# Re-planned engine queues of a one-layer decoder kernel, with two long VectorE steps cut into single ones

## The chip, the cores and the metric

One Trainium2 chip, all 8 cores. Each core runs the same program on its own two of the 16 sequences; no core waits for another. The time is device microseconds of the slowest core for one execution, and the median over executions is the number of a kernel.

## What is computed

A decoder layer on x (16 sequences, 128 tokens, 256 features), float32, in three blocks, each added to its input and followed by a LayerNorm without weights:

```
q, k, v = x @ w_aq, x @ w_ak, x @ w_av          # 16 heads of 128
p = softmax(rope(q) rope(k)^T / 128 + causal mask)
x = layernorm(x + (p v) @ w_ao)
kv = ctx (x) ctx                                 # 16 groups of 8 x 8 products, per token
y  = causal convolution of kv with ssm_kernel, + kv * D
x = layernorm(x + sum over i of y[i, j] * x[i])
shared = (silu(x @ sg) * (x @ su)) @ sd
experts: top 2 of 8 by x @ router, weight sigmoid(logit); silu(gate) * up, down
x = layernorm(x + shared + experts)
```

## The kernel before, in words

Every product that needs float32 accuracy is made of three products of halves: a weight is loaded raw (`load`, SyncE's queue), rounded to its high part (`set_hi`, a cast on ScalarE L730 or VectorE L911), and the rest is subtracted into its low part (`set_lo`, VectorE L916 or GpSimd L1238). Only `q0a` and `k0a`, the first pair of heads, are used raw.

The five engines each run one list of steps, written out by hand at the end of their block. A step waits on the semaphores that its helper names, and then issues its one or few instructions; within a list the order is fixed, so a step that waits holds everything behind it.

- Heads go in four groups of four. `project_qk(n)` (L393 to 395) makes the queries or keys of two heads for both sequences. VectorE rotates them in three steps, `cross(n)` L924, `scale(n)` L929, `rotate(n)` L938. There are two PSUM banks for them, so `project_qk(n)` waits for `rotate(n - 2)`.
- A unit is four heads of one sequence; there are eight, in the order `UNITS`. For unit i: `scores(i)` L423 (TensorE), `mask_max(i)` L950 (VectorE), `exp(i)` L746 (ScalarE), `invert(i)` L956 (VectorE), `normalise_probs(i)` L1243 (GpSimd), `turn_probs(i)` L434 (TensorE), `copy_probs(i)` L755 (ScalarE), `mix(i)` L446 (TensorE), `set_o_hi(i)` L762 (ScalarE), `set_o_lo(i)` L960 (VectorE), `out_proj_hi(i)` L467 and `out_proj_lo(i)` L475 (TensorE). `scores(4)` waits for `rotate(15)`.
- The convolution is six steps `convolve(s)` L489 of up to three groups. Each needs its Toeplitz blocks loaded (`load_toe`), the skip weight D added on their diagonal (`add_skip`, L967, all in SBUF) and `make_kv` (GpSimd, L1252 and L1255). The ring `toe` holds eight groups, so `load_toe(2)` waits for `convolve(0)`, and `load_toe(3)` for `convolve(1)` and `convolve(2)`.
- Then, per sequence b: the moments, GpSimd's power for the reciprocal deviation (`set_rstd`, L1262), `normalise_x1`, `turn_x1`, `make_terms` and, for b = 0, `add_terms` (L1016 to 1023), `normalise_x2`, `turn_x2`, the gate and up products of the shared and the eight experts (`shared_gate_up`, `gate_up`, L539 to 543), the choice of experts (`choose`, L1037 to 1042, `set_probs`, L1048 and L1051), `silu`, `set_h`, `turn_h`, and the down products `add_down_hi` L599 and `add_down_lo` L605.

Before anything is loaded TensorE multiplies zeros (`wake`, L370), 11 products.

Of the kernel before, what the change touches and what calls it, by code (L numbers as in the profile page):

```python
# [136 lines left out]
def program(nc, d, out):  # L137
# [135 lines left out]
    with block:  # L273
        @block.sync
        def _(sp):
# [80 lines left out]
        def _(pe):  # L356
# [278 lines left out]
            project_qk(12)
            convolve(0)
            scores(3)
            project_qk(13)
            mix(1)
            project_qk(14)  # L640
# [1 line left out]
            out_proj_hi(1)
            turn_probs(2)
            project_qk(15)
            convolve(1)
# [2 lines left out]
            mix(2)
            scores(4)
            convolve(2)  # L650
            scores(5)
# [724 lines left out]
```

## Time and profile before

| | |
|---|---|
| median of the 3 runs shown | 120.8 us (120.78 to 131.47) |
| the profiled execution's own time | 120.26 us |
| its span, first to last instruction, core 4 (the slowest) | 118.5 us |
| spans of the 8 cores | 117.7 to 118.5 us |
| mean granted TensorE clock, core 4 | 0.989 |
| TensorE busy in the span | 108.5 us, 92% |
| VectorE, ScalarE, GpSimd busy | 92.9, 59.9, 53.9 us |
| bytes read from HBM | 15.29 MB |

The span is what the profile shows; 1.8 us of the execution lie around it. "Busy" counts an instruction from its start to its end. Matmuls overlap, so a TensorE that reads as busy can still have a step that starts late; how late is seen from the distance of the starts. VectorE and ScalarE hand over at about 0.08 us before the end of the instruction before.

### The profile page before, as it was taken

Reading aid. Unit: us, or ns where it says so; the run is one execution under the profiler, and the core shown is the slowest. Engines: PE = TensorE matmul, PEld = TensorE weight load, DVE = VectorE, ACT = ScalarE, POOL = GpSimd, SP = SyncE. Lnnn points to the kernel's source line nnn. Section 1 sums busy time; section 2 is a strip of 40 time slices with the busy share of each in tenths; the row PEclk is TensorE's granted clock in tenths of the full one; section 3 lists DMA queues with packets and bytes.
Section 4 is the critical chain, followed back from the end, with each engine's and each line's share of the span. In section 5 each row is a group of like instructions: output and inputs, shape, how many; then the busy total and the mean of one; then the engine's idle time right before and its main releaser. Section 6 shows DMA issues by size and latency. Waiting matters only on the chain.

```text
span 118.5 us, 2286 instructions; the slowest of 8 cores (117.7 to 118.5 us)
## 1 busy us (share of the span) xinstructions
PE 108.5 (92%) x812; PEld 98.2 (83%) x812; DVE 92.9 (78%) x237; ACT 59.9 (51%) x159; POOL 53.9 (45%) x43
## 2 busy tenths in 40 slices
PE   6979899999999999999999999989999599999930
PEld 6957788999889999989998999977787379889820
DVE  0229978899799999999999986999369978744381
ACT  4203671597423897553997883838320515471300
POOL 1001779989899590759030304830979210000030
PEclk9999999999999999999999999999999999999995
DMA  3899988999999936995670000000000000000002
GB/s 96 198 303 313 303 282 210 265 291 290 277 279 285 326 134 204 256 267 169 216 220 7 0 0 0 6 3 0 0 0 0 0 0 0 6 0 0 0 3 89
DMA packets 7626, 15.69 MB, mean 132 GB/s; under 512 B 576, under 2 KB 4416, under 8 KB 7616
## 3 DMA queue, kind: packets, MB, share of 16 engines
q1 hardware_dynamic: 7616, 15.55, 44.6%
q8 instruction: 6, 0.10, 0.4%
q14 instruction: 4, 0.03, 0.1%
HBM read 15.29 MB, written 0.26 MB: 131 GB/s over the span
## 4 chain that ended last, share of the span: by engine, by line
PE 54%; DVE 25%; DMA 6%; issue 5%; ACT 3%; POOL 2%; SPq 2%; POOLq 1%; DVEq 0%; ACTq 0%
DMA wq_raw<-in_q0b 6%; PE bank L423 6%; PE bank L446 4%; PE bank L393 4%; DVE crossed L924 4%; DVE bank L929 3%; PE bank L467 3%; PE bank L599 3%; PE bank L395 3%; PE bank L394 3%; PE bank L489 3%; DVE rot L938 3%; DVE toe L967 3%; PE bank L543 2%; PE bank L539 2%
## 5 line engine op out<-in xcount | busy, mean ns | idle before, releaser
L1243 POOL TENSOR_TENSOR prob<-prob,rinv 128x512 f32<-128x512 f32 x8 | 8.4, 1046 | 13.9 <-DVE rinv L956 13.9
L1238 POOL TENSOR_TENSOR wq_lo<-wq_raw,wq_hi 128x1024 fp32r<-128x1024 f32 (+1 forms) x4 | 8.5, 2124 | 12.8 <-ACT wq_hi L730 12.8
L746 ACT ACTIVATE prob<-prob,nmax 128x128 f32<-128x128 f32 x32 | 12.5, 396 | 3.5 <-DVE nmax L950 3.5
L924 DVE TENSOR_TENSOR crossed<-bank,tables 128x512 f32<-128x512 f32 x16 | 10.9, 682 | 1.8 <-PE bank L395 1.8
L929 DVE TENSOR_TENSOR bank<-bank,tables 128x512 f32<-128x512 f32 x16 | 11.1, 695 | 0.3
L938 DVE TENSOR_TENSOR rot<-bank,crossed 128x512 f32<-128x512 f32 x16 | 10.9, 689 | 0.4
L1262 POOL TENSOR_TENSOR rstd_x<-var_x,half_neg 128x1 f32<-128x1 f32 x4 | 2.2, 551 | 16.5 <-DVE var_x L985 16.5
L467 PE MATMUL bank<-wo_both,oT_hi 128*128 128x256 f32 x64 | 9.3, 287 | 0.2 <-issue 0.2
L446 PE MATMUL bank<-probT,v 128*128 128x128 f32 x64 | 8.8, 281 | 0.6 <-ACT probT L755 0.4
L423 PE MATMUL bank<-rot 64*128 64x128 f32 x128 | 9.3, 285 | 0.0
L1238 POOL TENSOR_TENSOR wk_lo<-wk_raw,wk_hi 128x1024 fp32r<-128x1024 f32 (+1 forms) x4 | 8.5, 2136 | 1.3 <-ACT wk_hi L730 1.3
L730 ACT CAST wq_hi<-wq_raw 128x1024 fp32r<-128x1024 f32 (+1 forms) x4 | 3.8, 943 | 10.5 <-DMA wq_raw<-in_q0b 6.1
L809 ACT ACTIVATE gate<-bank,probs 128x128 f32<-128x128 f32 x16 | 4.9, 369 | 8.2 <-DVE probs L1051 5.1
L446 PEld LDWEIGHTS bank<-probT,v 128*128 128x128 f32 x64 | 7.8, 191 | 1.3 <-ACT probT L755 0.6
L1262 POOL TENSOR_TENSOR rstd_out<-var_out,half_neg 128x1 f32<-128x1 f32 x2 | 1.2, 598 | 16.7 <-DVE var_out L985 16.7
L393 PE MATMUL bank<-xT_hi,wq_hi 128*128 128x256 f32 x28 | 8.3, 298 | 0.4 <-POOL wq_lo L1238 0.4
L393 PE MATMUL bank<-xT_hi,wk_hi 128*128 128x256 f32 x28 | 8.4, 300 | 0.2 <-DVE rot L938 0.2
L423 PEld LDWEIGHTS bank<-rot 64*128 64x128 f32 x128 | 7.8, 187 | 0.9
L467 PEld LDWEIGHTS bank<-wo_both,oT_hi 128*128 128x128 f32 x64 | 8.1, 188 | 0.4 <-issue 0.4
L950 DVE CUSTOM_DVE_ANT_0 prob<-bank,consts 128x128 f32<-128x128 f32 x32 | 7.3, 285 | 0.8 <-PE bank L423 0.8
L395 PE MATMUL bank<-xT_lo,wk_hi 128*128 128x256 f32 x28 | 7.9, 283 | 0.0
L394 PE MATMUL bank<-xT_hi,wk_lo 128*128 128x256 f32 x28 | 7.9, 283 | 0.0
(135 smaller groups left out, 337.6 us busy)
## 6 DMA issues: line engine op xcount, KB each, us to landing
wv_raw<-in_v SPq DMA_DIRECT2D x4, 512.0 KB, 6.8
wo_raw<-in_o SPq DMA_DIRECT2D x4, 512.0 KB, 10.2
gu_raw<-in_g SPq DMA_DIRECT2D x4, 512.0 KB, 9.7
wq_raw<-in_q SPq DMA_DIRECT2D x3, 512.0 KB, 6.0
wk_raw<-in_k SPq DMA_DIRECT2D x3, 512.0 KB, 8.4
toe<-in_toe SPq DMA_DIRECT2D x2, 640.0 KB, 7.6
toe<-in_toe SPq DMA_DIRECT2D x2, 384.0 KB, 7.5
down_raw<-in_d SPq DMA_DIRECT2D x1, 640.0 KB, 9.2
```

Source lines behind the costliest of these rows:

```text
L393: nc.tensor.matmul(to, hi[:, k], x_hi[:, k], start=k == 0, stop=False)
L394: nc.tensor.matmul(to, lo[:, k], x_hi[:, k], start=False, stop=False)
L395: mm = nc.tensor.matmul(to, hi[:, k], x_lo[:, k], start=False, stop=k == BLK - 1)
L423: mm = nc.tensor.matmul(to, q, k, start=half == 0, stop=half == 1)
L446: mm = nc.tensor.matmul(ps_o[:, at], v[hg % RING][b][:, at], probT[i % 2][:, at], start=True, stop=True)
L467: nc.tensor.matmul(ps_r[b], oT[i % 2][0][:, j * P:(j + 1) * P], both[:, j, a], start=False, stop=False, skip_group_check=True)
L746: e = nc.scalar.activation(prob[i % 2][:, j], prob[i % 2][:, j], ACT.Exp, bias=nmax[i % 2][:, j:j + 1], scale=-1.0, accum_out=rsum[i % 2][ ...
L924: nc.vector.tensor_tensor(to, at, sines.unsqueeze(2).to_broadcast([P, 2, LOCAL, SEQ]), ALU.mult).then_inc(cross_set, 1)
L929: nc.vector.tensor_tensor(at, at, cos.unsqueeze(1).to_broadcast([P, 2 * LOCAL, SEQ]), ALU.mult).then_inc(scaled, 1)
L938: nc.vector.tensor_tensor(to, at, crossed[n % 2][:, ::-1], ALU.add).then_inc(rotated, 1)
L1238: nc.gpsimd.tensor_tensor(lo, raw, hi.bitcast(F32), ALU.subtract).then_inc(parts_set[name], 1)
L1243: nc.gpsimd.tensor_tensor(p, p, r, ALU.mult).then_inc(normed, 1)
```

## The change

- SyncE's loads in a new order: `xT`, `v0`, `q0a`, `k0a` at the start in place of `q0a`, `xT`, `v0`, `k0a`; `v1`, `ctx`, `k3`, `g3` and others elsewhere; `d1` and `d0` last.
- `wake`: 15 products in place of 11.
- The high part of `v0` is made on ScalarE instead of VectorE, the low part of `v1` on GpSimd instead of VectorE; the high part of `g1`, `d0`, `d1` on ScalarE instead of VectorE, that of `q3` on VectorE instead of ScalarE, the low part of `g2`, `o1`, `o2` on VectorE instead of GpSimd, that of `v3`, `g0` on GpSimd instead of VectorE.
- `project_v` waits for the low part of `xT` too.
- `add_skip` works on one group and is called 16 times (TensorE waits for as many as the step has groups); `add_terms`, `choose` and `set_probs` are cut into `add_terms(0)` to `(3)`, `choose` + `float_choice`, and `set_chosen(b, 0)`, `set_chosen(b, 1)` + `set_probs`. The instructions are the same.
- The lists of TensorE, ScalarE, VectorE and GpSimd are in a new order. In the lists below the calls of one line of the diff stand on one line, parted by semicolons.

```diff
-WAKE_PRODUCTS = 11
+WAKE_PRODUCTS = 15
...
 def project_v(hg, b):
...
+                    pe.wait_ge(xT_lo_set, 1)
...
 def convolve(s):
...
-                pe.wait_ge(toe_set[s], 1)
+                pe.wait_ge(toe_set[s], len(groups))
...
+            def add_skip(g):
...
+                nc.vector.scalar_tensor_tensor(out=diagonal, in0=ident, scalar=skip[:, g:g + 1], in1=diagonal,
+                                               op0=ALU.mult, op1=ALU.add).then_inc(toe_set[step_of(g)], 1)
...
+            def add_terms(step):
...
+                dve.wait_ge(term_set[0], 4 + step)
...
+            def float_choice(b):
+                dve.wait_ge(at_set, b + 1)
+                nc.vector.tensor_copy(top_atf[b], top_at[b][:, 0:TOPK]).then_inc(atf_set, 1)
...
+            def set_chosen(b, k):
...
+            def set_probs(b):
+                dve.wait_ge(chosen, TOPK * (b + 1))
...
@@ the list of @block.sync @@
-load("q0a")
 load_xT(); load("v0")
+load("q0a")
 load("k0a"); load_tables(); load("q0b"); load("k0b")
+load("q1"); load_consts(); load("k1")
 load("v1")
+load("o0")
-load("q1")
+load("q2"); load("v2"); load("g2")
-load("k1")
+load("k2")
-load_consts()
 load_ctx()
-load("v2")
+load_toe(0); load_toe(1)
-load("q2")
+load("q3")
-load("k2")
+load("o2"); load("g1"); load("k3"); load("v3"); load_toe(2)
-load("o0")
+load("o1")
 load("g0")
+load_x()
-load("o1"); load_toe(0); load("q3")
+load("g3")
-load("g2"); load("k3"); load("g1"); load("o2")
 load("gs")
-load_toe(1)
+load_toe(3)
-load_toe(2)
+load("o3"); load("d1")
 load("d0")
-load("v3"); load("d1"); load("g3"); load("o3"); load_x(); load_toe(3)
 store(0); store(1)
@@ the list of @block.tensor @@
 wake(); project_qk(0); project_qk(1); project_v(0, 0); project_qk(2)
+project_qk(3)
 project_v(0, 1)
-project_qk(3); project_v(1, 0)
 put_x(); project_qk(4); scores(0); project_qk(5)
+project_qk(6)
 scores(1)
+project_v(1, 0)
-project_qk(6)
+project_qk(7); turn_probs(0); project_qk(8)
 project_v(2, 0)
-project_qk(7); project_v(2, 1); project_qk(8)
 scores(2); project_qk(9)
+mix(0); project_v(2, 1); project_qk(10)
 project_v(1, 1)
-turn_probs(0); project_qk(10); mix(0)
 project_qk(11)
+convolve(0)
 turn_probs(1)
+project_qk(12); scores(3); mix(1); project_qk(13); project_qk(14); turn_probs(2); convolve(1); project_qk(15)
+out_proj_hi(1); convolve(2)
 out_proj_hi(0)
-project_qk(12); convolve(0); scores(3)
+scores(4)
-project_qk(13); mix(1); project_qk(14)
 out_proj_lo(0)
+mix(2); project_v(3, 0); scores(5)
-out_proj_hi(1); turn_probs(2); project_qk(15); convolve(1)
 out_proj_lo(1); turn_probs(3)
+out_proj_hi(2)
-mix(2); scores(4); convolve(2); scores(5)
 mix(3)
-out_proj_hi(2)
+turn_probs(4)
 scores(6)
-project_v(3, 0); turn_probs(4)
 out_proj_lo(2)
+convolve(3); turn_probs(5); mix(4); scores(7)
 out_proj_hi(3)
+out_proj_hi(4)
-mix(4); convolve(3)
 out_proj_lo(3)
-out_proj_hi(4); turn_probs(5)
 out_proj_lo(4); convolve(4)
-scores(7)
 mix(5)
+turn_probs(6)
 convolve(5); turn_x1(0)
-turn_probs(6)
 out_proj_hi(5)
+mix(6); turn_probs(7); project_v(3, 1); out_proj_hi(6); mix(7)
 out_proj_lo(5)
-mix(6); project_v(3, 1); turn_probs(7); out_proj_hi(6)
 turn_u()
-mix(7)
 out_proj_lo(6); out_proj_hi(7)
+out_proj_lo(7)
 turn_x2(0)
-out_proj_lo(7)
 shared_gate_up(0); gate_up(0, 0)
-gate_up(0, 1)
 turn_x1(1); put_x1()
+gate_up(0, 1); add_rows(0)
 gate_up(0, 2)
-add_rows(0)
 add_rows(1); turn_h(0, 0); gate_up(0, 3); add_down_hi(0, 0)
+turn_x2(1)
 put_x2()
-turn_x2(1)
 add_down_lo(0, 0)
+shared_gate_up(1)
 turn_h(0, 1)
-shared_gate_up(1); turn_h(0, 2)
 gate_up(1, 0); gate_up(1, 1); gate_up(1, 2)
+turn_h(0, 2); gate_up(1, 3)
 turn_h(1, 0)
-gate_up(1, 3)
 add_down_hi(0, 1)
+add_down_hi(1, 0); add_down_lo(0, 1); turn_h(1, 1); add_down_hi(0, 2); add_down_lo(1, 0); add_down_lo(0, 2)
+add_down_hi(1, 1)
 gate_up(1, 4)
-add_down_hi(1, 0); turn_h(1, 1); add_down_lo(0, 1)
 turn_h(1, 2)
-add_down_lo(1, 0); add_down_hi(0, 2); add_down_hi(1, 1); add_down_lo(0, 2)
 add_down_lo(1, 1)
+add_down_hi(1, 2)
 turn_h(1, 3)
-add_down_hi(1, 2)
 add_down_lo(1, 2); add_down_hi(1, 3); add_down_lo(1, 3)
@@ the list of @block.scalar @@
+set_hi("v0")
 set_xT_hi(); set_hi("q0b"); set_hi("k0b")
+set_hi("q1")
 copy_v(0, 0)
+set_hi("k1")
 set_hi("v1")
-set_hi("q1")
+set_hi("q2")
 copy_v(0, 1)
-set_hi("k1")
+exp(0)
 set_hi("v2")
-exp(0)
 copy_v(1, 0)
-set_hi("q2")
+set_hi("o0")
 set_hi("k2")
+copy_probs(0); exp(1); set_hi("g2")
 copy_v(2, 0)
-exp(1); set_hi("o0")
 copy_v(2, 1)
-set_hi("q3"); copy_probs(0)
 set_o_hi(0); copy_v(1, 1); set_hi("k3"); exp(2)
+copy_probs(1); copy_y(0); set_o_hi(1); set_hi("g1"); set_hi("o2"); exp(3); set_hi("v3"); copy_probs(2); copy_y(1)
+copy_y(2)
 set_hi("g0")
-copy_probs(1)
+set_hi("gs"); set_o_hi(2)
 set_hi("o1")
-copy_y(0); set_hi("o2"); set_o_hi(1); exp(3)
+exp(4)
-copy_probs(2); set_hi("gs")
 copy_probs(3)
-copy_y(1); set_o_hi(2); set_hi("v3"); exp(4); set_hi("o3"); copy_y(2); set_o_hi(3)
 exp(5); copy_v(3, 0)
+set_o_hi(3)
 copy_probs(4); exp(6)
+set_hi("o3")
 set_o_hi(4)
+copy_probs(5)
 copy_y(3)
+exp(7)
-set_hi("g2"); copy_probs(5)
 copy_y(4); set_o_hi(5); copy_y(5)
-exp(7)
 copy_probs(6); set_o_hi(6)
+set_hi("d0"); copy_probs(7)
 copy_v(3, 1)
-copy_probs(7)
+set_o_hi(7)
 warm()
-set_o_hi(7)
 set_x2T_hi(0)
+set_hi("d1")
 shared_silu(0); squash(0); silu(0, 0); silu(0, 1); silu(0, 2); set_hT_hi(0, 0)
+set_x2T_hi(1)
 silu(0, 3)
-set_x2T_hi(1); set_hT_hi(0, 1)
 shared_silu(1); squash(1); silu(1, 0); silu(1, 1)
+set_hT_hi(0, 1); silu(1, 2)
 set_hT_hi(0, 2)
-silu(1, 2)
+silu(1, 3)
 set_hT_hi(1, 0)
-silu(1, 3)
+set_hT_hi(1, 1)
 silu(1, 4)
-set_hT_hi(1, 1)
 set_hT_hi(1, 2); set_hT_hi(1, 3)
@@ the list of @block.vector @@
 set_zeros()
+set_lo("v0")
 set_xT_lo()
-set_hi("v0"); set_lo("v0")
 cross(0); scale(0); rotate(0); cross(1); scale(1); rotate(1)
-set_lo("v1")
 cross(2); scale(2); cross(3); rotate(2); scale(3); rotate(3); cross(4)
-mask_max(0)
 scale(4); rotate(4)
+mask_max(0)
 cross(5)
-mask_max(1)
 scale(5); rotate(5); cross(6)
+invert(0)
 scale(6); rotate(6); cross(7); scale(7)
+mask_max(1)
 rotate(7)
-invert(0)
 cross(8)
-invert(1)
+add_skip(1)
 scale(8)
-rotate(8)
 add_skip(0); cross(9)
+rotate(8); add_skip(2); add_skip(5); set_hi("q3"); invert(1)
 scale(9); rotate(9); cross(10)
+set_o_lo(0); mask_max(2)
 scale(10); rotate(10)
-mask_max(2)
 cross(11); scale(11); rotate(11)
-set_hi("g1")
 cross(12)
-set_o_lo(0)
+invert(2); add_skip(3); add_skip(4)
 scale(12); rotate(12)
+mask_max(3)
-add_skip(1); invert(2)
 cross(13)
-mask_max(3)
+add_skip(6)
 scale(13); cross(14); rotate(13)
+scale(14); add_skip(7); add_skip(8)
 set_o_lo(1)
-add_skip(2)
+cross(15); rotate(14); scale(15); rotate(15)
 invert(3)
-scale(14); cross(15); scale(15); rotate(14); rotate(15); set_lo("g0")
+set_lo("g2"); add_skip(10)
 mask_max(4)
+set_lo("o2")
 set_o_lo(2)
+add_skip(9)
-set_lo("v3")
+set_lo("o1"); add_skip(11); add_skip(14)
 invert(4)
+add_skip(15)
 mask_max(5)
-set_hi("g3"); set_lo("o3")
+set_lo("g1")
-set_o_lo(3); set_hi("d0"); add_skip(3)
 invert(5); mask_max(6)
+set_o_lo(3)
-add_skip(5)
+add_skip(13)
-set_hi("d1")
+set_hi("g3"); invert(6)
-add_skip(4)
+add_skip(12); set_lo("gs"); set_lo("o3"); mask_max(7)
 set_o_lo(4)
-set_lo("g1"); invert(6); set_lo("gs")
 add_x(); moments_of("x1", 0, x1[0]); normalise_x1(0)
-mask_max(7)
+invert(7)
 set_o_lo(5); make_terms(0, 0)
-invert(7)
 make_terms(0, 1)
-add_terms()
+add_terms(0)
 set_o_lo(6)
+add_terms(1); add_terms(2); add_terms(3)
 moments_of("x2", 0, ps_n[0][:, DIM:])
+set_o_lo(7)
 normalise_x2(0)
-set_o_lo(7)
+moments_of("x1", 1, ps_r[1])
 set_x2T_lo(0)
-moments_of("x1", 1, ps_r[1])
 normalise_x1(1); choose(0)
+float_choice(0); make_terms(1, 0); set_chosen(0, 0); set_chosen(0, 1)
 set_shared_h(0); set_probs(0)
-make_terms(1, 0)
 make_terms(1, 1); set_h(0, 0); set_h(0, 1); moments_of("x2", 1, ps_n[1][:, DIM:]); normalise_x2(1); set_hT_lo(0, 0)
 set_h(0, 2)
+set_x2T_lo(1)
 set_h(0, 3)
-set_x2T_lo(1)
 choose(1)
+float_choice(1); set_chosen(1, 0); set_chosen(1, 1); set_probs(1)
 set_shared_h(1)
-set_probs(1); set_hT_lo(0, 1)
 set_h(1, 0); set_h(1, 1)
+set_hT_lo(0, 1); set_hT_lo(0, 2)
 set_hT_lo(1, 0); set_h(1, 2); set_h(1, 3)
-set_hT_lo(0, 2)
 set_hT_lo(1, 1)
+add_x2(); moments_of("out", 0, o_tok[0])
 set_h(1, 4); set_hT_lo(1, 2)
-add_x2()
+normalise_out(0)
 set_hT_lo(1, 3)
-moments_of("out", 0, o_tok[0])
 moments_of("out", 1, ps_d[1])
-normalise_out(0)
 normalise_out(1)
@@ the list of @block.gpsimd @@
 nc.gpsimd.memset(half_neg, -0.5).then_inc(const_set, 1); set_lo("q0b"); set_lo("k0b"); set_lo("q1"); set_lo("k1")
+set_lo("v1"); set_lo("q2"); normalise_probs(0); set_lo("v2"); set_lo("k2")
 make_kv(0)
-set_lo("v2")
 make_kv(1)
-set_lo("q2")
+set_lo("q3")
-set_lo("k2"); normalise_probs(0)
+normalise_probs(1)
 set_lo("o0")
+set_lo("k3"); normalise_probs(2)
 make_kv(2)
-normalise_probs(1); set_lo("q3")
+set_lo("v3")
-set_lo("k3")
 make_kv(3)
-normalise_probs(2); set_lo("o1")
 normalise_probs(3)
-set_lo("o2")
 normalise_probs(4); normalise_probs(5)
+normalise_probs(6); set_lo("g3")
 set_rstd("x1", 0)
-normalise_probs(6)
+normalise_probs(7); set_lo("g0"); set_rstd("x2", 0)
 set_lo("d0")
-normalise_probs(7)
+set_rstd("x1", 1)
-set_rstd("x2", 0)
+set_rstd("x2", 1)
 set_lo("d1")
-set_rstd("x1", 1); set_lo("g2"); set_lo("g3"); set_rstd("x2", 1)
 set_rstd("out", 0); set_rstd("out", 1)
```

## Rows read from the trace of the kernel before

**Rows 1.** Windows: stretch, length, busy PE, PEld, DVE, ACT, POOL (instructions), clock, DMA.

```profile
12.90:51.20 38.30, 38.05 (x313) 35.45 (x313) 35.44 (x84) 24.25 (x58) 31.09 (x21) 1.00 0.89 259
...
51.20:85.98 34.78, 33.84 (x292) 31.45 (x293) 30.68 (x85) 22.81 (x68) 13.66 (x11) 1.00 0.22 70
...
85.98:97.67 11.69, 10.28 (x56) 7.89 (x56) 10.00 (x24) 2.82 (x10) 6.16 (x5) 1.00 0.00 0
...
97.67:113.50 15.83, 15.63 (x110) 14.29 (x108) 9.23 (x31) 6.61 (x20) 0.05 (x1) 1.00 0.01 2
```

**Rows 2.** Timeline of the opening, TensorE and VectorE: start, duration, engine, line, [idle before].

```profile
5.91 2.26 PE L391 MATMUL bank<-xT_raw,wq_raw 128*128 128x256 f32 x8
...
8.10 0.69 DVE L911 CAST wv_hi<-wv_raw 128x1024 fp32r<-128x1024 f32 x1 [2.72 <-DMA wv_raw<-in_v]
...
9.17 1.96 PE L391 MATMUL bank<-xT_raw,wk_raw 128*128 128x256 f32 x8 [1.00 <-DMA wk_raw<-in_k0a]
...
12.90 0.36 PE L393 MATMUL bank<-xT_hi,wq_hi 128*128 128x256 f32 x1 [0.37 <-POOL wq_lo L1238]
```

**Rows 3.** Timeline of GpSimd and VectorE, instructions that lie over each other, and free ones.

```profile
32.08 2.40 POOL L1238 TENSOR_TENSOR wo_both<-wo_raw,wo_both 128x1024 fp32r<-128x1024 f32 x1
...
33.65 2.36 DVE L967 SCALAR_TENSOR_TENSOR toe<-consts,toe 128x128 f32<-128x128 f32 x3
...
34.44 1.09 POOL L1252 TENSOR_TENSOR kv<-ctx 128x512 f32<-128x512 f32 x1
...
46.95 0.87 DVE L967 SCALAR_TENSOR_TENSOR toe<-consts,toe 128x128 f32<-128x128 f32 x3
...
53.67 2.37 POOL L1238 TENSOR_TENSOR wo_both<-wo_raw,wo_both 128x1024 fp32r<-128x1024 f32 x1
...
55.60 1.51 DVE L916 TENSOR_TENSOR gu_lo<-gu_raw,gu_hi 128x1024 fp32r<-128x1024 f32 x1
...
58.82 1.22 DVE L916 TENSOR_TENSOR wv_lo<-wv_raw,wv_hi 128x1024 fp32r<-128x1024 f32 x1
```

**Rows 4.** Timeline of the choice of experts, both sequences, VectorE and GpSimd.

```profile
87.70 4.73 POOL L1238 TENSOR_TENSOR gu_lo<-gu_raw,gu_hi 128x1024 fp32r<-128x1024 f32 x2
...
88.78 1.34 DVE L1042 CAST top_atf<-top_at 128x2 f32<-128x2 uint32 x1
...
90.23 2.41 DVE L1048 TENSOR_SCALAR chosen<-consts,top_atf,sig 128x8 f32<-128x8 f32 x2
...
102.10 0.48 DVE L1048 TENSOR_SCALAR chosen<-consts,top_atf,sig 128x8 f32<-128x8 f32 x2
```

**Rows 5.** The list of waits: who waited for whom, us in all, times, longest.

```profile
ACT gate L809 <- DVE probs L1051: 5.1, 2, 4.1
```

**Rows 6.** Timeline, VectorE and ScalarE, from a mask to the next low part.

```profile
48.40 0.28 DVE L950 CUSTOM_DVE_ANT_0 prob<-bank,consts 128x128 f32<-128x128 f32 x1
...
51.04 0.68 DVE L960 TENSOR_TENSOR oT_lo<-bank,oT_hi 128x512 fp32r<-128x512 f32 x1
...
56.98 1.09 ACT L730 CAST wv_hi<-wv_raw 128x1024 fp32r<-128x1024 f32 x1
```

**Rows 7.** The page's costliest groups, exponentials and scores: busy in all, mean ns of one.

```profile
L746 ACT ACTIVATE prob<-prob,nmax 128x128 f32<-128x128 f32 x32 | 12.5, 396 | 3.5 <-DVE nmax L950 3.5
...
L423 PE MATMUL bank<-rot 64*128 64x128 f32 x128 | 9.3, 285 | 0.0
```

**Rows 8.** Timeline of TensorE between two output projections and around a transpose.

```profile
64.73 0.72 PE L475 MATMUL bank<-wo_both,oT_lo 128*128 128x256 f32 x4
...
68.46 0.72 PE L475 MATMUL bank<-wo_both,oT_lo 128*128 128x256 f32 x4
...
69.97 0.60 PE L434 MATMUL bank<-consts,prob 128*128 128x128 f32 x4
```

**Rows 9.** Timeline of the end, TensorE and VectorE.

```profile
113.34 0.38 PE L605 MATMUL bank<-down_both,hT_lo 128*128 128x256 f32 x1
...
114.01 0.42 DVE L980 BATCH_NORM_STATS2 stats_out<-bank 128x6 f32<-128x256 f32 x1
```

More of the change, by code:

```diff
@@ L76, with step_of @@
 ALL_Y = max(copied(f"y{s}") for s in range(len(CONV)))
+def step_of(group):
+    return next(s for s, groups in enumerate(CONV) if group in groups)
 def g_bank(b, i):
@@ L612, in _ @@
             project_qk(2)
+            project_qk(3)
             project_v(0, 1)
-            project_qk(3)
-            project_v(1, 0)
             put_x()
@@ L619, in _ @@
             project_qk(5)
+            project_qk(6)
             scores(1)
-            project_qk(6)
+            project_v(1, 0)
+            project_qk(7)
+            turn_probs(0)
+            project_qk(8)
             project_v(2, 0)
-            project_qk(7)
-            project_v(2, 1)
-            project_qk(8)
             scores(2)
             project_qk(9)
+            mix(0)
+            project_v(2, 1)
+            project_qk(10)
             project_v(1, 1)
-            turn_probs(0)
@@ L630, in _ @@
-            project_qk(10)
-            mix(0)
             project_qk(11)
+            convolve(0)
             turn_probs(1)
-            out_proj_hi(0)
[L635 to L640, printed above, removed]
+            project_qk(12)
+            scores(3)
+            mix(1)
+            project_qk(13)
+            project_qk(14)
+            turn_probs(2)
+            convolve(1)
+            project_qk(15)
@@ L641, in _ @@
+            out_proj_hi(1)
+            convolve(2)
+            out_proj_hi(0)
+            scores(4)
             out_proj_lo(0)
[L642 to L645, printed above, removed]
+            mix(2)
+            project_v(3, 0)
+            scores(5)
             out_proj_lo(1)
             turn_probs(3)
[L648 to L651, printed above, removed]
+            out_proj_hi(2)
             mix(3)
-            out_proj_hi(2)
+            turn_probs(4)
@@ L654, in _ @@
             scores(6)
-            project_v(3, 0)
-            turn_probs(4)
             out_proj_lo(2)
+            convolve(3)
+            turn_probs(5)
+            mix(4)
+            scores(7)
             out_proj_hi(3)
-            mix(4)
-            convolve(3)
+            out_proj_hi(4)
             out_proj_lo(3)
-            out_proj_hi(4)
-            turn_probs(5)
             out_proj_lo(4)
             convolve(4)
-            scores(7)
             mix(5)
+            turn_probs(6)
@@ L1097, in _ @@
             set_zeros()
+            set_lo("v0")
             set_xT_lo()
-            set_hi("v0")
-            set_lo("v0")
             cross(0)
@@ L1126, in _ @@
             scale(7)
+            mask_max(1)
             rotate(7)
-            invert(0)
             cross(8)
-            invert(1)
+            add_skip(1)
             scale(8)
-            rotate(8)
             add_skip(0)
             cross(9)
+            rotate(8)
+            add_skip(2)
+            add_skip(5)
+            set_hi("q3")
+            invert(1)
             scale(9)
@@ L1137, in _ @@
             cross(10)
+            set_o_lo(0)
+            mask_max(2)
             scale(10)
             rotate(10)
-            mask_max(2)
             cross(11)
@@ L1143, in _ @@
             rotate(11)
-            set_hi("g1")
             cross(12)
-            set_o_lo(0)
+            invert(2)
+            add_skip(3)
+            add_skip(4)
             scale(12)
             rotate(12)
-            add_skip(1)
-            invert(2)
+            mask_max(3)
             cross(13)
-            mask_max(3)
+            add_skip(6)
             scale(13)
@@ L1155, in _ @@
             rotate(13)
+            scale(14)
+            add_skip(7)
+            add_skip(8)
             set_o_lo(1)
-            add_skip(2)
+            cross(15)
+            rotate(14)
+            scale(15)
+            rotate(15)
             invert(3)
-            scale(14)
-            cross(15)
-            scale(15)
-            rotate(14)
-            rotate(15)
-            set_lo("g0")
+            set_lo("g2")
+            add_skip(10)
             mask_max(4)
+            set_lo("o2")
             set_o_lo(2)
-            set_lo("v3")
+            add_skip(9)
+            set_lo("o1")
+            add_skip(11)
+            add_skip(14)
             invert(4)
+            add_skip(15)
             mask_max(5)
-            set_hi("g3")
-            set_lo("o3")
-            set_o_lo(3)
-            set_hi("d0")
-            add_skip(3)
+            set_lo("g1")
             invert(5)
             mask_max(6)
-            add_skip(5)
-            set_hi("d1")
-            add_skip(4)
+            set_o_lo(3)
+            add_skip(13)
+            set_hi("g3")
+            invert(6)
+            add_skip(12)
+            set_lo("gs")
+            set_lo("o3")
+            mask_max(7)
             set_o_lo(4)
-            set_lo("g1")
-            invert(6)
-            set_lo("gs")
             add_x()
```

169 lines of the change are left out of this document (87 added, 82 removed).

## The prediction

> **What bounds the kernel now.** I read the windows first. From 12.90 to 85.98 us TensorE is hardly ever without work: 38.05 of 38.30 and 33.84 of 34.78 us [rows 1]. In the next stretch it has 10.28 of 11.69, and after it 15.63 of 15.83. VectorE is the second engine: 35.44 of 38.30 us in the stretch of the projections, because 16 rotations of three steps go through it. GpSimd has 31.09 there, then only 13.66 of 34.78. So the order of the lists can win only what TensorE stands still for. Up to the first projection made of halves that is 1.0 us for `k0a` and 0.4 us before 12.90 [rows 2]; later 0.25 + 0.94 + 1.41 + 0.20 = 2.8 us of windows in which it is idle [rows 1]. Behind the late idle time stands a wait of ScalarE for the experts' weights: 5.1 us in two waits, 4.1 the longer [rows 5].
>
> Next I read what VectorE and GpSimd do to each other. The three `add_skip` of the first convolution take 2.36 us at 33.65, and 0.87 at 46.95 [rows 3]. Over the first lie GpSimd's 2.40 us at 32.08 and 1.09 at 34.44. In the choice of the first sequence the cast of two numbers takes 1.34 us and the two products of eight numbers 2.41, against 0.48 for these two in the second sequence [rows 4]; GpSimd runs two low parts, 4.73 us from 87.70. The cast ends at 90.1, halfway through these, and the products at 92.6, just behind their end at 92.4. So a VectorE instruction on SBUF waits for the GpSimd instruction that is running, and one that has waited longer goes first. A low part on VectorE, which reads two SBUF tiles, shows it once and weakly: 1.51 us at 55.60 against 1.22 at 58.82, with GpSimd's 2.37 from 53.67, which ends 0.4 us after its start [rows 3].
>
> The page *SBUF — State Buffer* of the Trainium skill, section "two separate sides", says that VectorE and GpSimd share one pair of ports, that an instruction holds it to its end, and that a VectorE instruction with two SBUF inputs contends too. By that rule low parts wait like the rest, and the trace agrees as far as the 0.3 us go; by a rule for copies alone they would not, and the sum would be the one of the first rival.
>
> **The start.** Bytes ahead decide. `v0` was third and landed at 8.10 (1.0 MB with what is ahead of it) [rows 2]; now `q0a` is third, with the same bytes, so the first projection starts at 8.1 instead of 5.91. It takes 1.6 to 1.9 us (8 matmuls, 2.26 with the overlap). `k0a` is fourth as before, landed at 9.17, and is no longer waited for: second projection at 9.8, values at 11.4, and the third projection at 13.0, where `q0b` let it start at 12.90. Cost 0.1 us, from nothing to +0.5 if `q0a` lands late. The eleven old products were over by 5.91, so one takes at most 5.91 / 11 = 0.54 us, and the four added ones end by 5.91 + 2.15 = 8.06: the load hides them. I take 0; were `q0a` there at 6, they would cost up to 2.1. `v0`'s high part on ScalarE is ready by 8, before anything asks for it.
>
> **The projections.** TensorE's work is the same in all, only its order differs. VectorE loses the low part of `v1` (1.22). The `add_skip` of one group are now 0.3 us each, and they meet GpSimd again: I lay the new list along the old durations and find 0.9 us lost for `add_skip(1)`, 0.6 for `(0)` and 0.9 for `(4)`, against 2.36 - 0.87 = 1.5 for the old three and some for the old cast of `g1`. The last of the 16 projections then starts within 0.3 us of the old distance to the work done. I count 0 here (-0.5 to +0.7).
>
> **The early block.** `set_hi("v3")` now stands behind `exp(3)` on ScalarE, and `set_lo("v3")` is GpSimd's. Both follow `mask_max(3)`. From the start of that mask: 0.9 for itself, 1.56 for the exponentials (12.5 us / 8 [rows 7]), 1.09 for the high part [rows 6], and 0.1 for the hand-overs: GpSimd starts at +3.65. On VectorE follow `cross(13)`, `add_skip(6)`, `scale(13)`, `cross(14)`, `rotate(13)`, `scale(14)`: A full step comes every 0.6 us (0.68 less the 0.08 of hand-over), and the mask with three of them took 51.04 - 48.40 = 2.64 [rows 6], so 0.84 without; here it is 0.84 + 5 x 0.6 + 0.3 = 4.1. So `add_skip(7)` comes 0.4 us after GpSimd has begun 2.4 us of work, and `add_skip(8)` then waits for `make_kv(3)`, 1.09. VectorE loses 2.8 us, `convolve(2)` stands right behind `project_qk(15)` and `out_proj_hi(1)`, 1.4 us too early, and `scores(4)` waits 0.7 more for `rotate(15)`. Price 2.1 us. The margin is 0.4 us, so it can pass: then 0.
>
> **The late block.** GpSimd now has `normalise_probs(6)` and then `set_lo("g3")`, and VectorE has, right behind `invert(6)`, `add_skip(12)`, `set_lo("gs")`, `set_lo("o3")`. `out_proj_hi(4)` needs the last of these. From the end of `scores(6)`: 0.9 mask, 1.56 exponentials with ScalarE half a microsecond behind, 0.2: `invert(6)` ends at +3.4. Unblocked, 0.3 + 0.6 + 1.22 bring `o3` at +5.6. Blocked, it is behind 1.04 of probabilities, 0.6 of `gs`, 2.40 of `g3`: +8.8. TensorE arrives at `out_proj_hi(4)` after one low and one high output projection, a mix and a convolution (68.46 - 64.73 = 3.73), four transposes (0.35, next start after 69.97) and the scores (1.16): +5.3 [rows 7, 8]. It stands 3.5 us instead of 0.3: price 3.2 us, bounds 0 and 3.6.
>
> **The choice.** After the reciprocal deviation of `x1` for the second sequence GpSimd has nothing on until the next one, since `g2`, `g3` are elsewhere and `d1` is behind. The cast loses 1.34 - 0.17 (I take the smallest VectorE instruction in the place) = 1.2 us and the products 2.41 - 0.48 = 1.9. `probs` comes 3.1 us earlier. Against it: `set_lo("d0")`, 2.4 us, now stands ahead of that deviation and delays it by 0.9; ScalarE's `d1`, a wide cast, delays the first gate by 0.3, which nobody feels. TensorE used 11.69 us from the first shared gate to the first down product, 1.4 us of it idle and some in late starts, and starts the stretch 1 us sooner after the second norm because the last output projections are done: gain 2.1 us, between 1.0 and 2.8.
>
> **The end.** The second sequence's moments waited for the first's: TensorE's last matmul ends at 113.72, they begin at 114.01 [rows 9]; now the first's are done before. With the shorter GpSimd power that is 0.4 us. `gate_up(1, 4)` comes later, and what is behind it (1.4 us of matmuls) no longer covers its path over silu, `h`, transpose and halves: +0.4. Together 0. `normalise_out(0)` ahead of `set_hT_lo(1, 3)` finds its power ready. `d0` and `d1` are loaded last but land some 10 us before use.
>
> **Sum.** Without blocks: 0.1 + 0 - 2.1 + 0 = -2.0 on a profiled execution of 120.3 us (span 118.5 and 1.8 around it). The median shown is 120.8, so 118.8. With the early block 120.9, with the late one 122.0, with both 124.1. A measurement of this kernel can tell about 2% from no change, which is 118.4 to 123.2.
>
> **The cases.** *Forecast, one of the two blocks bites, 43%.* The late one is the likelier: it has no 0.4 us margin, but rests on one weak row. 121.6 us, own range 120.4 to 122.6. *First rival, no block, 27%:* low parts don't wait, and ScalarE is later than I think. For it: the single 0.3 us. Against: all sixteen `add_skip` are exposed. 118.8, and 117.3 if TensorE's other late starts go too. *Second rival, both blocks, 28%, slower than before:* VectorE is then the bound between 50 and 76 us, at the two places named; 124.1. It decides from `add_skip(7)` starting after `set_lo("v3")` and `set_lo("o3")` ending later than 5.3 us behind `scores(6)`. *Third, 2%:* the choice gains nothing, since `x1` of the second sequence comes later than its products did: 123 and more.
>
> Faster by over 2%: the no-block case when it gives 0.4 us more, 18%. Within 2%: its rest and the forecast, 54%. Slower by over 2%: most of both blocks and the third, 28%. Range for 8 in 10: 117.9 to 124.3.
>
> **What would show it.** `add_skip(7)` of more than 1.5 us with GpSimd's L1238 for `wv_lo` over it, and a TensorE idle before the third convolution (early block). `wo_both` on VectorE of over 2.5 us and a TensorE gap of 3 us before an L467 near 70 us (late block). L1042 at 0.17 and L1048 at 0.5 us for both sequences, and ScalarE's wait for `probs` down from 5.1 to some 2 us (the choice). TensorE's L391 starting at 8.1. I am wrong if low parts run at 1.22 us under GpSimd's, or if VectorE waits for a load in the middle, `q3` above all, which lands just when its cast is due.

## The result, and the profile after

The changed kernel is slower: 1.038 times the time of the kernel before, 95% interval 1.031 to 1.046. On the median of before, 120.8 us, that is 120.8 x 1.038 = 125.4 us. In most executions of the changed kernel, and in some executions of every other kernel, one or both dies ran at a lower clock for most of the program; the comparison leaves these out, "undisturbed" below means executions, or cores, without that, and where a kernel has no such execution the spans of its undisturbed cores are compared. The profiled execution is undisturbed and took 125.05 us; over all executions the undisturbed cores of the changed kernel took 119.7 to 125.9 us, median 121.8. The list of the profiled execution's cores, span and mean granted TensorE clock:

```profile
core 0: 120.7 us, clock 0.988
core 1: 121.3 us, clock 0.979
core 2: 120.2 us, clock 0.991
core 3: 122.2 us, clock 0.975
core 4: 120.2 us, clock 0.991
core 5: 122.1 us, clock 0.975
core 6: 122.1 us, clock 0.975
core 7: 123.0 us, clock 0.968
```

Before, the slowest core took 118.5 us. Three cores take 120.2 to 120.7 us and five 121.3 to 123.0, and those five have the lower clock. So there are two differences: about 2 us on every core, and here up to 2.8 more on some. Core by core, from the third projection to the first shared gate, cores 0, 2 and 4 take 77.80 to 77.87 us, cores 1, 3, 5 and 6 take 79.17 to 79.27, and core 7 takes 81.13. The windows of core 4, which kept its clock, then of cores 3 and 7, which did not (columns as in rows 1; cut at the third projection, `project_qk(15)`, the first shared gate, the first down product, and the end of TensorE):

```profile
12.47:49.69 37.22, 37.22 (x305) 34.46 (x305) 33.06 (x84) 23.92 (x57) 29.56 (x19) 1.00 0.88 260
49.69:90.33 40.64, 35.69 (x301) 32.58 (x301) 35.95 (x86) 24.25 (x71) 17.80 (x13) 1.00 0.23 66
90.33:99.66 9.33, 9.33 (x55) 8.09 (x56) 6.39 (x22) 3.94 (x11) 1.75 (x4) 1.00 0.01 2
99.66:115.69 16.03, 15.60 (x110) 14.34 (x108) 10.52 (x34) 6.38 (x20) 3.48 (x3) 1.00 0.00 1
...
50.16:92.30 42.14, 37.19 (x302) 34.06 (x301) 35.95 (x86) 24.26 (x71) 17.78 (x13) 0.96 0.24 70
75.20:78.60 3.40, 3.40 (x16) 3.40 (x17) 1.35 (x9) 1.65 (x8) 0.00 (x0) 0.50 0.00 0
...
49.82:93.10 43.28, 38.28 (x301) 35.20 (x301) 35.98 (x86) 24.24 (x71) 17.78 (x13) 0.92 0.22 62
74.03:80.86 6.83, 6.04 (x28) 6.04 (x28) 3.37 (x14) 1.65 (x8) 0.28 (x1) 0.50 0.00 1
```

Against [rows 1], which is core 4 too: from the third projection to the first shared gate 37.22 + 40.64 = 77.86 us where it was 85.98 - 12.90 = 73.08 (take the two stretches together, since the new list moves work from one into the other); from there to the first down product 9.33 where it was 11.69; the opening 12.47 where it was 12.90, the last down products 0.2 more, and what is behind them 0.5 less. Sum: 4.8 - 2.4 - 0.4 + 0.2 - 0.5 = +1.7, and the spans are 120.2 and 118.5.

The 4.8 us stand at two places. The timelines of core 7 show them; each place has its rows of VectorE (DVE) first, then GpSimd (POOL), then TensorE (PE). The first place is around `add_skip(7)` and `(8)`, the second around `set_lo("o3")`:

```profile
50.28 3.42 DVE L975 SCALAR_TENSOR_TENSOR toe<-consts,toe 128x128 f32<-128x128 f32 x2
...
50.09 2.41 POOL L1262 TENSOR_TENSOR wv_lo<-wv_raw,wv_hi 128x1024 fp32r<-128x1024 f32 x1 [3.98 <-ACT wv_hi L735]
52.44 1.11 POOL L1276 TENSOR_TENSOR kv<-ctx 128x512 f32<-128x512 f32 x1
...
53.80 0.48 PE L494 MATMUL bank<-kv,toe 128*128 128x144 f32 x2 [1.34 <-issue]
...
56.88 1.16 PE L428 MATMUL bank<-rot 64*128 64x128 f32 x16 [0.49 <-DVE rot L946]
...
69.91 1.55 DVE L924 TENSOR_TENSOR gus_lo<-gus_raw,gus_hi 128x528 fp32r<-128x528 f32 x1
71.38 3.38 DVE L924 TENSOR_TENSOR wo_both<-wo_raw,wo_both 128x1024 fp32r<-128x1024 f32 x1
...
69.82 1.07 POOL L1267 TENSOR_TENSOR prob<-prob,rinv 128x512 f32<-128x512 f32 x1 [2.07 <-DVE rinv L964]
70.86 2.83 POOL L1262 TENSOR_TENSOR gu_lo<-gu_raw,gu_hi 128x1024 fp32r<-128x1024 f32 x1
...
71.11 1.21 PE L472 MATMUL bank<-wo_both,oT_hi 128*128 128x256 f32 x8
74.82 2.07 PE L472 MATMUL bank<-wo_both,oT_hi 128*128 128x256 f32 x8 [2.50 <-DVE wo_both L924]
76.69 1.91 PE L480 MATMUL bank<-wo_both,oT_lo 128*128 128x256 f32 x8
```

The two `add_skip` take 3.42 us, where free ones take 0.3 each, and end as `v3`'s low part and then `make_kv(3)` end. `set_lo("o3")` takes 3.38 us, where the low part in [rows 3] took 1.22: it waits until `g3`'s low part is done (73.69) and then needs its 1.1. TensorE stands still for 1.34 and 0.49 us behind the first, and for 2.50 us behind the second. Then see the eight matmuls of L472: 1.21 us at 71.11, and 2.07 us at 74.82, with the granted clock at 0.50 from 74.03 on. Two lines of the list of waits (who waited for whom, us in all, times, longest); the first wait is new, the second is the one of [rows 5], down from 5.1:

```profile
PE bank L472 <- DVE wo_both L924: 2.5, 1, 2.5
...
ACT gate L814 <- DVE probs L1059: 3.5, 2, 2.5
```

And the choice of experts on core 7, which answers to [rows 4], with the reciprocal deviation that now stands behind `d0`'s low part:

```profile
95.37 0.17 DVE L1049 CAST top_atf<-top_at 128x2 f32<-128x2 uint32 x1
...
97.14 0.48 DVE L1054 TENSOR_SCALAR chosen<-consts,top_atf,sig 128x8 f32<-128x8 f32 x2
...
91.44 2.38 POOL L1262 TENSOR_TENSOR down_both<-down_raw,down_both 128x1024 fp32r<-128x1024 f32 x1
93.78 0.55 POOL L1286 TENSOR_TENSOR rstd_x<-var_x,half_neg 128x1 f32<-128x1 f32 x1
```

### The profile page after: what moved, and what is told of

Same layout as the page of the kernel before. It is cut to its first block, busy times and chain, and to the rows that moved or that the text cites. A ratio compares the mean times of both kernels' runs of the same rounds, so it can differ in the third digit from the quotient of the medians.

```text
span 123.0 us, 2321 instructions; the slowest of 8 cores (120.2 to 123.0 us)
## 1 busy us (share of the span) xinstructions
PE 111.7 (91%) x820; PEld 102.0 (83%) x820; DVE 92.9 (76%) x234; ACT 62.6 (51%) x162; POOL 54.8 (45%) x43
## 4 chain that ended last, share of the span: by engine, by line
PE 68%; DVE 15%; issue 7%; DMA 4%; ACT 2%; SPq 1%; POOLq 0%; POOL 0%; DVEq 0%
PE bank L428 5%; PE bank L472 5%; PE bank L397 5%; PE bank L451 5%; DMA wq_raw<-in_q0a 4%; PE bank L398 4%; PE bank L399 4%; PE bank L480 4%; PE bank L544 3%; PE bank L362 3%; DVE toe L975 3%; PE bank L548 3%; PE bank L545 3%; PE bank L364 3%; PE bank L395 3%
## 5 line engine op out<-in xcount | busy, mean ns | idle before, releaser
L1267 POOL TENSOR_TENSOR prob<-prob,rinv 128x512 f32<-128x512 f32 x8 | 9.3, 1160 | 12.6 <-DVE rinv L964 12.5
L472 PE MATMUL bank<-wo_both,oT_hi 128*128 128x256 f32 x64 | 10.3, 307 | 2.5 <-DVE wo_both L924 2.5
L472 PEld LDWEIGHTS bank<-wo_both,oT_hi 128*128 128x128 f32 x64 | 8.9, 205 | 3.3 <-DVE wo_both L924 2.7
L975 DVE SCALAR_TENSOR_TENSOR toe<-consts,toe 128x128 f32<-128x128 f32 x16 | 10.6, 681 | 0.0
L494 PE MATMUL bank<-kv,toe 128*128 128x144 f32 x32 | 8.0, 337 | 1.3 <-issue 1.3
L1262 POOL TENSOR_TENSOR wv_lo<-wv_raw,wv_hi 128x1024 fp32r<-128x1024 f32 x3 | 7.2, 2407 | 4.0 <-ACT wv_hi L735 4.0
L767 ACT CAST oT_hi<-bank 128x512 fp32r<-128x512 f32 x8 | 4.7, 585 | 7.3 <-PE bank L451 5.3
```

The costliest lines, as they stand in the source:

```text
L472: nc.tensor.matmul(ps_r[b], oT[i % 2][0][:, j * P:(j + 1) * P], both[:, j, a], start=False, stop=False, skip_group_check=True)
L975: nc.vector.scalar_tensor_tensor(out=diagonal, in0=ident, scalar=skip[:, g:g + 1], in1=diagonal, op0=ALU.mult, op1=ALU.add).then_inc(toe_s ...
L1262: nc.gpsimd.tensor_tensor(lo, raw, hi.bitcast(F32), ALU.subtract).then_inc(parts_set[name], 1)
L1267: nc.gpsimd.tensor_tensor(p, p, r, ALU.mult).then_inc(normed, 1)
```

## The experiments

The first four ran on one chip, the next four on another, the ninth on a third. Beside them the kernel before had undisturbed cores with a median span of 118.2, 118.2 and 118.3 us, and its undisturbed executions took 120.3 to 121.5 us.

**1. `g3`'s low part made short.** GpSimd makes one column of it; the product takes the high part a second time, so the output lacks that correction.

```
# set_lo, GpSimd
+ if name in ("g3",): hi, lo, raw = (w[:, 0:1, 0:1] for w in (hi, lo, raw))
# gate_up
+ if name in ("3",): lo = hi
```

> The changed kernel, but GpSimd subtracts the low part of g3 in one column only, and the second product of gate_up on g3 takes the high part again; all else, the order too, is as it was. Theory (VectorE's set_lo(o3) waits for GpSimd's g3, which took 2.83 us over it, and TensorE's idle time behind it lets the clock fall on some cores): set_lo(o3) falls from 3.38 to 1.2 us, the idle time before out_proj_hi(4) from 2.7 to some 0.5 us, no core shows half clock in the middle, spans 117.5 to 118.5 us in place of 120.2 to 123.0, time about 120. Rival (o3 is late for itself, by its load or by exp(6) and the cast ahead of it, and GpSimd merely lies beside it): set_lo(o3) ends within 0.5 us of where it did, time 124 to 125.

Measured: 20 undisturbed cores, 117.4 to 119.1 us, median 118.2. On core 4 `set_lo("o3")` takes its own time, and the stretch to the first shared gate is 38.46 us where core 4 of the changed kernel had 40.64. The granted clock is 1.00 from 70 to 85 us on all six undisturbed cores of the profiled execution, and the mean clock of the twenty is 0.986 and more. Timeline of VectorE on core 4:

```profile
71.21 1.21 DVE L926 TENSOR_TENSOR wo_both<-wo_raw,wo_both 128x1024 fp32r<-128x1024 f32 x1
```

And the window of that stretch:

```profile
49.65:88.11 38.46, 35.63 (x301) 32.53 (x301) 33.80 (x86) 24.24 (x71) 15.63 (x13) 1.00 0.23 68
```

So the late wait costs 2.2 us on a core that keeps its clock, and the fall of the clock goes with it.

**2. `v3`'s low part made short**, in the same way; the values of the last four heads lack the correction.

```
+ if name in ("v3",): hi, lo, raw = (w[:, 0:1, 0:1] for w in (hi, lo, raw))
# project_v
+ if hg == 3: lo = hi
```

> The changed kernel, but GpSimd subtracts the low part of v3 in one column only, and project_v(3, b) takes the high part again. Theory: add_skip(7) and add_skip(8) take 0.34 us each in place of 2.37 and 1.12 (make_kv(3) may still hold one of them for up to 1.1), convolve(2) and scores(4) start 2 us earlier, and the late block with its clock stays: time 122.5 to 123.5. Rival (VectorE was behind anyway, or the gain is eaten by the later wait for o3): time within 0.7 us of the changed kernel's.

Measured: one undisturbed execution, 122.7 us; 26 undisturbed cores, 118.0 to 121.2, median 119.8; 20 of them have a mean clock under 0.985, so the fall of the clock stays. Windows of core 2, whose clock stayed, and core 3, whose clock did not:

```profile
49.46:88.13 38.67, 35.41 (x301) 32.48 (x301) 34.01 (x86) 24.23 (x71) 15.53 (x13) 1.00 0.20 66
...
50.47:90.56 40.09, 36.80 (x301) 33.92 (x301) 34.04 (x86) 24.26 (x71) 15.52 (x13) 0.96 0.22 71
73.80:77.20 3.40, 3.40 (x18) 3.40 (x18) 1.10 (x7) 1.65 (x8) 0.00 (x0) 0.50 0.00 0
```

The two `add_skip` on core 2, in the timeline of VectorE, which took 3.42 us in the changed kernel (the 1.47 us left are a wait for `make_kv(3)`):

```profile
49.92 1.47 DVE L977 SCALAR_TENSOR_TENSOR toe<-consts,toe 128x128 f32<-128x128 f32 x2
```

The early wait is worth 40.64 - 38.67 = 2.0 us. Both cores still wait for `o3`; 3.4 us at a granted clock of 0.50 cost core 3 40.09 - 38.67 = 1.4 us more. Core 3 of the changed kernel shows the same, 42.14 - 40.64 = 1.5, and core 7, with 6.8 us at that level, 43.28 - 40.64 = 2.6.

**3. The idle time filled.** Everything waits as in the changed kernel, but TensorE gets 11 products of the identity with itself between `out_proj_hi(3)` and `out_proj_hi(4)`.

```
  out_proj_hi(3)
+ fill()                      # 11 matmuls into ps_y, after y3 is copied
  out_proj_hi(4)
```

> The changed kernel with 11 more products of ident on ident between out_proj_hi(3) and out_proj_hi(4), where TensorE is idle for 2.7 us. They add about 2.5 us of work and nothing that anyone waits for. Theory (the clock falls on some cores because of that idle time, and costs them 2 to 2.8 us): no core shows half clock between 70 and 85 us, all spans 120.2 to 121 us, time 122.3 to 123. Rival (the fall is not tied to that idle time, or the products delay the projections): time at 125 or above, half clock still on some cores.

Measured: one undisturbed execution, 122.74 us, cores 119.8 to 120.9; all 32 undisturbed cores lie between 119.4 and 120.9, with mean clocks of 0.987 and more. Core 7, timeline of TensorE:

```profile
72.41 2.72 PE L501 MATMUL bank<-consts 128*128 128x128 f32 x22
74.93 1.23 PE L472 MATMUL bank<-wo_both,oT_hi 128*128 128x256 f32 x8
```

And the window in which the clock had fallen:

```profile
74.00:82.00 8.00, 8.00 (x71) 7.97 (x70) 5.67 (x19) 4.16 (x16) 2.28 (x3) 1.00 0.01 3
```

`out_proj_hi(4)` starts as late as in the changed kernel and now takes 1.23 us, not 2.07. The fall of the clock comes from the idle time, not from anything in the work behind it, and without it the slowest core is 120.9 us where it was 123.0. From the third projection to the first shared gate all eight cores now take 77.74 to 77.96 us, which is what cores 0, 2 and 4 of the changed kernel took; so the added products cost nothing here. Of the changed kernel's 82 undisturbed cores 60 had a mean clock under 0.985; of the kernel before not one of 182, on three chips, had.

**4. Both GpSimd steps moved.** Nothing is left out of the computation here.

```
# ScalarE                     # GpSimd
  exp(3)                      - set_lo("v3")
- set_hi("v3")                  make_kv(3)
  copy_probs(2)               + set_lo("v3")
  copy_y(1)                     ...
+ set_hi("v3")                  normalise_probs(6)
                              + pool.wait_ge(parts_set["o3"], 2)
                                set_lo("g3")
```

> The changed kernel, computing all: ScalarE makes the high part of v3 behind copy_y(1) in place of ahead of copy_probs(2), GpSimd makes make_kv(3) ahead of the low part of v3, and GpSimd waits for the low part of o3 before it begins that of g3. Theory (two port waits and the clock are all that the new plan lost): add_skip(7) and (8) at 0.34 us, set_lo(o3) at 1.2 to 2 us, time 117 to 118.5, faster than before by 2 to 3%. Rival (the waits only move: project_v(3, 0) becomes late on v3, or add_terms and the x1 chain meet g3): time 120 to 123.

Measured: 20 undisturbed cores at 115.1 to 116.4 us, median 115.85, 2.4 under the kernel before. The two `add_skip` and `set_lo("o3")` on core 5, timeline of VectorE:

```profile
50.46 0.61 DVE L975 SCALAR_TENSOR_TENSOR toe<-consts,toe 128x128 f32<-128x128 f32 x2
...
69.25 1.21 DVE L924 TENSOR_TENSOR wo_both<-wo_raw,wo_both 128x1024 fp32r<-128x1024 f32 x1
```

The window of the stretch on core 5:

```profile
50.00:86.12 36.12, 35.16 (x300) 32.46 (x301) 31.08 (x86) 24.70 (x70) 16.00 (x11) 1.00 0.26 80
```

From the third projection, which starts at 12.86 on that core, to the gate it is 73.26 us, as good as the 73.08 of the kernel before. The two waits together are 40.64 - 36.12 = 4.5 us.

**5. The kernel before, its choice of experts freed.** `g2` and `g3` get one column of their low parts on GpSimd and their high parts twice; that correction is missing from the output.

```
+ if name in ("g2", "g3",): hi, lo, raw = (w[:, 0:1, 0:1] for w in (hi, lo, raw))
+ if name in ("2", "3",): lo = hi
```

> The kernel before, with the low parts of g2 and g3 cut to one column on GpSimd (their gate products take the high part a second time), so that GpSimd has nothing long on while the first sequence's experts are chosen. Theory, the choice gains what the two low parts of 4.73 us held back: the cast falls from 1.34 to 0.17 us, the two products from 2.41 to 0.5 us, and the stretch from the first shared gate to the first down product from 11.69 to about 9.3 us, as in the changed kernel (9.34); the undisturbed cores' span falls by 2.0 us, from 118.3 to 116.3. Rival, the gain of that stretch comes from the order of TensorE's work and the earlier second norm: the instructions get shorter but the stretch stays above 11 us and the span above 117.8 us.

Measured: ratio 0.977 (0.969 to 0.984); three undisturbed executions at 118.11 to 118.27 us, 44 undisturbed cores with a median of 115.9. The window from the shared gate to the first down product on core 4:

```profile
86.26:95.59 9.33, 9.33 (x55) 8.13 (x56) 7.07 (x24) 2.93 (x10) 1.79 (x5) 1.00 0.00 0
```

And the cast in its timeline of VectorE:

```profile
89.05 0.17 DVE L1044 CAST top_atf<-top_at 128x2 f32<-128x2 uint32 x1
```

The 9.33 us are to the hundredth what the changed kernel has, with the old order of all lists. It holds on every core: 9.32 to 9.33 us on the six undisturbed ones here, 9.31 to 9.35 on the eight of the changed kernel, 11.67 to 11.69 on the eight of the kernel before. What GpSimd no longer does there is enough for the whole gain of the choice; the new order adds nothing to it.

**6. The kernel before with the new start**: loads `xT`, `v0`, `q0a`, `k0a`, 15 products, `v0`'s high part on ScalarE.

> The kernel before with the start of the changed one alone: loads in the order xT, v0, q0a, k0a; values first; 15 products on zeros; v0's high part on ScalarE. My prediction had the first projection at 8.1 us and 0.1 us lost. The changed kernel showed it at 7.06 us on one core and nearer 8 on another. Theory, the new start gains because q0a lands at about 7 us and k0a is waited for no longer: third projection at 12.0 to 12.5 us where it was 12.9, span of the undisturbed cores 117.5 to 118.0 where it was 118.3. Rival, the start is worth nothing by itself: within 0.2 us of 118.3, either because q0a lands at 8 us on most cores or because VectorE is late at the rotations anyway.

Measured: only two undisturbed cores, 117.4 and 118.8 us, which decides nothing by itself. The opening can be read on all eight cores, since the granted clock is 0.98 and more up to the third projection. That projection starts at 12.01 to 13.39 us, mean of the eight cores 12.70. In the kernel before it is 11.79 to 13.23, mean 12.67, and in the changed one 11.97 to 13.12, mean 12.66. The start is worth nothing; the theory had rested on one core on which `q0a` came early.

**7. The changed kernel with 11 products on zeros.**

```
- WAKE_PRODUCTS = 15
+ WAKE_PRODUCTS = 11
```

> The changed kernel with 11 products on zeros. Theory, the four added ones are hidden behind the load of q0a: first projection at the same time within 0.1 us (about 7 to 8 us by core), clock the same, span the same within 0.3 us. Rival one, they delay the start: first projection up to 0.9 us sooner on the cores where q0a lands first, span 0.5 us shorter. Rival two, without them TensorE stands idle over 1 us ahead of the first projection and its clock is granted later: span 0.5 us or more longer, the granted clock below one for longer at the start.

Measured: 22 undisturbed cores with a median of 123.55 us, where the changed kernel had 121.8 (on another chip). The third projection comes at a mean of 14.28 us, where it was 12.66 in the changed kernel and 12.70 in experiment 6, which ran on the same chip as this one. The load is not the reason: the first projection starts at a mean of 7.78 us here, at 7.73 in experiment 6 and at 7.64 in the changed kernel. The first projection on cores 0 and 5, timeline of TensorE:

```profile
7.66 1.97 PE L395 MATMUL bank<-xT_raw,wq_raw 128*128 128x256 f32 x8 [1.54 <-DMA wq_raw<-in_q0a]
...
7.38 3.22 PE L395 MATMUL bank<-xT_raw,wq_raw 128*128 128x256 f32 x8 [1.97 <-DMA wq_raw<-in_q0a]
```

And windows around it, of the same two cores:

```profile
7.66:9.46 1.80, 1.80 (x8) 1.60 (x9) 1.67 (x2) 0.33 (x1) 0.00 (x0) 1.00 1.03 306
...
9.00:11.00 2.00, 2.00 (x6) 1.55 (x6) 0.82 (x2) 1.11 (x2) 0.46 (x1) 0.50 1.02 284
```

Core 0 stood idle for 1.54 us and kept its clock; core 5 stood for 1.97 and fell to 0.50 during its first projection. The other six stood for 1.88 to 2.67 us, and their clock fell too. In the changed kernel, with 15 products, TensorE stands at most 1.52 us ahead of its first projection and the clock is 1.00 up to the third projection on all eight cores. Rival two holds: the four added products shorten the idle time that the later `q0a` brings.

**8. The moved version again**, the kernel of experiment 4.

> Once more the kernel with both long GpSimd steps moved: v3's high part one step earlier on ScalarE and its low part behind make_kv(3), and g3's low part only after o3 is ready. It computes all of the reference. On the cores that ran at full clock it stood at 115.1 to 116.4 us where the kernel before stands at 117.6 to 118.8. Theory: the ratio to the kernel before is 0.98 (0.976 to 0.984), its slowest core's span 116.4 and its time 118.2 us. Rival, the earlier cores were a lucky choice, and the slowest of all eight is where the gain goes: within 0.8 us of before.

Measured: four undisturbed cores only, 115.2, 115.8, 116.6 and 118.6 us; no ratio can be had. The 118.6 has a mean clock of 0.982; which stretch it fell in isn't in the profiled execution. An idle time ahead of the first projection is a candidate, as core 7 of the profiled execution stood 2.43 us there (and kept its clock); that is not shown.

**9. The moved version with the old start**: loads `q0a`, `xT`, `v0`, `k0a`, 11 products, `v0`'s high part on VectorE, else as in 4. It computes everything.

> The kernel with both long GpSimd steps moved (v3's high part one step earlier, its low part behind make_kv(3); g3's low part only after o3), and now with the start of the kernel before: loads q0a, xT, v0, k0a, 11 products, v0's high part on VectorE. It computes all of the reference. Theory, the new start is worth nothing (third projection at a mean of 12.67 us over the cores in both kernels, 12.71 in the kernel before with the new start) and the whole gain of the moved version is the choice of the experts (about 2.2 us): the third projection stays at 12.7 us, the spans at 115.2 to 116.6 us, the ratio to the kernel before 0.98 (0.976 to 0.984). Rival, the new start carries part of the gain through what it leaves ahead of VectorE: span 116.8 us and more, ratio above 0.985.

Measured: four undisturbed executions at 118.48 to 118.71 us, ratio 0.982 (0.973 to 0.991); 48 undisturbed cores at 115.0 to 117.4, median 115.95. Third projection at a mean of 12.70 us. The window of the stretch of the two waits on core 3:

```profile
49.48:85.53 36.05, 35.07 (x300) 32.39 (x301) 31.12 (x86) 24.63 (x70) 15.99 (x11) 1.00 0.22 73
```

This kernel is faster than both: the interval of its ratio lies below 1. Its gain on the median core, 118.3 - 115.95 = 2.35 us, is that of experiment 5, 118.2 - 115.9 = 2.3: the freed choice is all that the plan had to give, and it gives it once the two waits are gone. (The two experiments ran on two chips, each beside the kernel before.)

## Why the prediction was wrong

I forecast 121.6 us with one wait; it was 125.4 with both, outside the range. Two steps failed: the choice of the case, one block in place of two, and a term that the sum lacks altogether, TensorE's lower clock behind the idle time. Step by step:

- **The bound, and that VectorE waits for GpSimd: right.** All the waits end with a GpSimd instruction. The rule in *SBUF — State Buffer* of the Trainium skill, section "two separate sides", that an instruction holds the shared ports to its end and that one with two SBUF inputs contends, had a weak row behind it; 3.38 against 1.21 us for the same low part, with and without `g3` on GpSimd, now shows it plainly. The case built on its opposite got 27%, on a row of 0.3 us, and that was the first wrong step.
- **The early block: the step that failed in the choice of the case.** "The margin is 0.4 us, so it can pass." It was 0.2 (GpSimd started at 50.09, `add_skip(7)` was due at 50.28), and it didn't pass. Its price, 2.1, was right (2.0). The two blocks were treated as nearly separate chances, though both hang on the one premise above. The second rival, both blocks, is what came, and it had 28%.
- **The late block: right, over-sized.** 3.2 us forecast; 2.2 measured by experiment 1 against the changed kernel, 2.5 by experiment 2 against 4. I had TensorE stand 3.5 us; it stands 2.5. Counted from the end of `scores(6)` on core 7, `o3` was ready at +8.0 us and not at +8.8, and TensorE was there at +5.6 and not at +5.3.
- **No term for TensorE's clock: the step that failed in the sum.** Nothing in the sum of the second rival follows from the idle time itself. It leaves TensorE at its 1.2 GHz level for 3.4 to 6.8 us on five of eight cores, 1.4 to 2.6 us each, and the time is that of the slowest core. With that term left out the walk gives 124.1; by the cores that kept their clock it would have been 120.7 + 1.8 = 122.5, so the walk was 1.6 too high and the missing term 2.3 (123.0 - 120.7) or more. The two errors partly cancel, and that the 124.1 of the second rival comes within 1.3 us of the measured 125.4 is luck. Of the 1.6, 0.7 to 1.0 is the late block, 0.3 the choice, and 0.5 the median of 120.8 that I took as the base in place of the profiled 120.3.
- **The start: right in the sum, wrong in the reasons.** 0.1 us forecast, 0.0 in the mean over cores. `q0a` lets the first projection start at 6.98 to 8.20 us, not at 8.1. Of the added products I wrote that the load hides them, which is true, and took 0 for them, which isn't what they are worth: without them the opening loses 1.6 us.
- **The projections: right**, 73.26 us to the gate with the waits moved, 73.08 before.
- **The choice: right.** 2.1 forecast, 2.36 measured, and experiment 5 shows that it is by the mechanism given. ScalarE's wait for `probs` fell from 5.1 to 3.5 us, not to the 2 that I had named as the sign. `set_rstd("x1", 1)` does come late behind `d0` and costs nothing that the 9.33 us show.
- **The end: near.** 0 forecast; +0.2 in the last products and -0.5 behind them.

## What to carry to other kernels

Before a long instruction is placed on GpSimd, list what VectorE has due in SBUF in the next 2.4 us and who waits for that; a plan that counts each engine alone calls it free. When two bad cases rest on one premise, give them one chance together. And price an idle time of TensorE twice: for its length, and for the clock that can be lost on some of the cores, since the slowest core is what is timed. In experiment 3 a few products that nobody reads, put into a gap that was known, cost nothing and kept the clock.
